# Turned maxima and outputs in the score banks, and the first attention's values in two parts behind the second and fourth head

**Profiler page.** The page is one execution under the profiler, slowest core; times in us unless marked ns, Lnnn a source line. Parts: engine busy times, 40 slices in busy tenths (PEclk is TensorE's granted clock), DMA queues, the critical chain, the costliest instruction groups (busy, mean ns, idle before and its releaser), DMA issues.

```text
span 1892.0 us, 35986 instructions
## 1 busy us (share of the span) xinstructions
PE 1808.7 (96%) x13888; PEld 1022.1 (54%) x13904; DVE 1332.2 (70%) x1914; ACT 1141.1 (60%) x2188; POOL 383.2 (20%) x435
## 2 busy tenths in 40 slices
PE   6998999999999999999888899999999999999997
PEld 5883333333333333334555555555555547888886
DVE  6878888999889999872765777777777733433333
ACT  3330788888888888887333266676667763333332
POOL 5432111100000000001111122323310102344333
PEclk9995999999999999999999699999999999999999
DMA  6594334445433333301689656675747401211110
GB/s 236 202 265 101 63 52 62 61 62 81 63 52 52 55 52 52 52 19 25 229 258 305 119 92 100 99 109 79 102 63 92 66 11 48 72 62 44 44 45 23
DMA packets 176589, 173.71 MB, mean 92 GB/s; under 512 B 80076, under 2 KB 132828, under 8 KB 174396
## 3 DMA queue, kind: packets, MB, share of 16 engines
q1 hardware_dynamic: 172860, 164.09, 44.0%
q0 software_dynamic: 1648, 5.13, 0.8%
q10 hardware_dynamic: 1936, 2.50, 0.4%
HBM read 98.85 MB, written 71.30 MB: 90 GB/s over the span
## 4 chain that ended last, share of the span: by engine, by line
PE 72%; DVE 18%; ACT 3%; issue 3%; DMA 2%; POOL 1%; SPq 1%; POOLq 0%; ACTq 0%; DVEq 0%
PE a_s L965 18%; PE a_o_ps L992 17%; DVE rmax L872 13%; PE a_ring L941 7%; PE g_gate_ps L1967 5%; PE g_down_ps L2006 5%; PE g_up_ps L1967 5%; PE r_pair_ps L536 4%; PE a_ring L979 2%; ACT a_p L814 2%; PE a_s L911 2%; PE r_v_ps L523 1%; PE f_row_ps L1522 1%; PE a_ring L911 1%; DMA k_scr<-f_parts 1%
## 5 line engine op out<-in xcount | busy, mean ns | idle before, releaser
L814 ACT ACTIVATE a_p<-a_s 128x512 f32<-128x512 f32 (+1 forms) x1632 | 869.7, 590 | 286.1 <-PE a_s L965 175.3
L872 DVE TENSOR_REDUCE rmax<-a_ring 128x1 f32<-128x1024 f32 (+3 forms) x944 | 891.4, 966 | 167.7 <-PE a_ring L941 133.1
L992 PE MATMUL a_o_ps<-a_p,v 128*32 128x256 f32 (+3 forms) x5624 | 486.6, 422 | 1.1 <-ACT a_p L814 0.5
L941 PE MATMUL a_ring<-k,q 62*128 62x512 f32 (+3 forms) x896 | 347.5, 465 | 8.9 <-DVE rmax L872 8.8
L965 PE MATMUL a_s<-q,k 64*128 64x512 f32 (+3 forms) x1132 | 350.0, 401 | 6.0 <-ACT a_p L814 2.8
L941 PE MATMUL a_ring<-a_k,a_q 62*128 62x512 f32 (+3 forms) x896 | 322.0, 431 | 0.0
L965 PE MATMUL a_s<-a_q,a_k 64*128 64x512 f32 (+3 forms) x1044 | 311.4, 390 | 3.9 <-ACT a_p L814 3.2
L965 PEld LDWEIGHTS a_s<-q,k 64*128 64x128 f32 x1132 | 171.2, 190 | 165.6 <-ACT a_p L814 128.5
L965 PEld LDWEIGHTS a_s<-a_q,a_k 64*128 64x128 f32 x1044 | 153.4, 185 | 137.8 <-ACT a_p L814 106.9
L992 PEld LDWEIGHTS a_o_ps<-a_p,v 128*32 128x32 f32 x5624 | 113.2, 108 | 207.2 <-issue 100.5
L941 PEld LDWEIGHTS a_ring<-k,q 62*128 62x128 f32 x896 | 156.9, 204 | 39.1 <-DVE rmax L872 32.2
(11 more groups left out here) (203 smaller groups left out, 2393.2 us busy)
## 6 DMA issues: line engine op xcount, KB each, us to landing
v<-v_scr SPq DMA_DIRECT2D x64, 256.0 KB, 12.6
q<-q_scr SPq DMA_DIRECT2D x108, 128.0 KB, 7.2
k<-k_scr SPq DMA_DIRECT2D x54, 256.0 KB, 9.0
a_q<-q_scr SPq DMA_DIRECT2D x96, 128.0 KB, 7.3
a_k<-k_scr SPq DMA_DIRECT2D x48, 256.0 KB, 9.3
v_scr<-r_v SPq DMA_DIRECT2D x8, 1024.0 KB, 4.4
q_scr<-r_parts SPq DMA_DIRECT2D x16, 512.0 KB, 4.1
k_scr<-r_parts SPq DMA_DIRECT2D x16, 512.0 KB, 3.4
```

Of the source, the lines that this page charges most:

```text
L814: nc.scalar.activation(probs[j % 2][:, h:h + heads, lo:hi], s_ps[n % SB][:, 0:heads * (hi - lo)].rearrange("p (n w) -> p n w", n=heads), A ...
L872: nc.vector.tensor_reduce(out, scores, AX.X, ALU.max).then_inc(ring_free, 1)
L941: last = nc.tensor.matmul(ps[:, bank, at:at + hi - lo], q[rows, qt // CT, h + i, qt % CT * P:(qt % CT + 1) * P], k[rows, h + i, lo:hi], st ...
L992: last = nc.tensor.matmul(o_ps[h * VW:(h + 1) * VW, lo:hi], va[g % VSETS][:, kt, h, :], probs[j % 2][:, h, lo:hi], start=kt == 0 and lo == ...
```

**Timings so far.**

| what | value |
|---|---|
| median of 3 executions | 1895.06 us (1890.59 to 1901.49) |
| profiled execution, its own time | 1893.85 us |
| profiled execution, span | 1892.0 us |
| busy over the span: TensorE matmul, VectorE, ScalarE, GpSimd | 96%, 70%, 60%, 20% |
| first attention, 400 to 500 us: TensorE, VectorE, ScalarE | 98.47, 90.06, 83.75 us |
| causal attention, 1200 to 1300 us: TensorE, VectorE, ScalarE | 98.90, 76.35, 70.01 us |
| granted TensorE clock, mean of the span | 0.972 of full speed |

**Computes.**

```python
def _L0_attn_ref(x, q_w, k_w, v_w, q_b, k_b, v_b, out_w, out_b):      # 16 heads of 16, S = 1024
    q, k, v = (x @ w.T + b, split into heads)
    q, k = apply_rope(q), apply_rope(k)
    probs = softmax(einsum('bhqd,bhkd->bhqk', q, k) * 16 ** -0.5)      # no mask
    return (probs @ v, heads joined) @ out_w.T + out_b

def _L0_ffn_ref(h, ln1_w, ln2_w, Wq, Wk, Wv, Wo, A, B, W_in_base, W_up_base, W_down):
    attn = causal attention of _rmsnorm(h, ln1_w), 16 heads of 16      # masked softmax
    mod = 0.1 * tanh(attn @ A)
    n = _rmsnorm(h, ln2_w)
    gate = silu(n @ W_in_base.T + mod * (n @ A) @ B)
    return h + (gate * (n @ W_up_base.T)) @ W_down.T

x = x + _layernorm(_L0_attn_ref(_layernorm(x), ...))
x = x + _layernorm(_L0_ffn_ref(_layernorm(x), ...))
```

**Patch.** Both transposes now go through the three score banks: `banks_of` puts a turn of the maxima and a turn of the output into the sequence of score pieces of a tile, and all readers of those banks, the two copies included, are counted by `exp_done`. The ring holds only score maxima (and the next stage's first products). In the first attention the maxima are turned in tile 2 of a half and the output in tile 4, where before they went through the ring at tile 0 and tile 1; in the causal one in tiles 1 and 2. The reciprocal moves from tile 3 to tile 6 in the first attention. The value products of a tile of the first attention are made behind the second and the fourth head of the next tile, and the first head of a group now has a maximum product beside it.

```diff
@@ ring_of @@
-                if i == 0 and g >= 0 and turned[0] < GROUPS:
-                    here.insert(1 if causal else 2, ("turn", *turned))
-                if i == 1 and done_before[0] >= 0:
-                    here.append(("out", *done_before))
@@ attention @@
+        TURN_AT, OUT_AT, INVERT_AT = (1, 2, 3) if causal else (2, 4, 6)
+
+        def banks_of(g, c, kt):
+            work, i = [("piece", g, c, piece) for piece in pieces_of(g, kt, c)], kt - key_tiles(c)[0]
+            if i == TURN_AT and (g, c) != halves[-1]:
+                work.insert(1 if causal else 2, ("turn", *halves[HALVES * g + c + 1]))
+            if i == OUT_AT and (g, c) != halves[0]:
+                work.insert(1 if causal else 2, ("out", *halves[HALVES * g + c - 1]))
+            return work
@@ ScalarE: copy_turned @@
-                act.wait_ge(ring_full, number + 1)
+                n = bank_number[kind, g, c]
+                act.wait_ge(s_full, n + 1)
...
-                    nc.scalar.copy(o_sb[c][:], bank_of(number)[:, 0, :]).then_inc(turned_free, 1)
+                    nc.scalar.copy(o_sb[c][:], s_ps[n % SB][:]).then_inc(exp_done, 1)
@@ TensorE @@
+            def turn(kind, g, c):
+                n = bank_number[kind, g, c]
+                if kind == "turn":
+                    pe.wait_ge(ring_free, turn_after[g, c])
+                else:
+                    pe.wait_ge(o_copied, HALVES * g + c + 1)
+                if n >= SB:
+                    pe.wait_ge(exp_done, n - SB + 1)
+                if kind == "turn":
+                    last = nc.tensor.transpose(s_ps[n % SB][0:GH * CT, 0:P], row_max[g % 2][:, c, :, :].rearrange("p h t -> p (h t)"), p.ident[:])
+                else:
+                    for t in range(CT):
+                        last = nc.tensor.transpose(s_ps[n % SB][:, t * P:(t + 1) * P], o_sb[c][:, t * P:(t + 1) * P], p.ident[:])
+                last.then_inc(s_full, 1)
@@ whole_group @@
                         for h in range(GH):
                             make_next(heads)
-                            if g + 1 < GROUPS and (c or kt or h):
+                            if g + 1 < GROUPS:
                                 make_maximum()
-                            if h % 2 == 0:
-                                if maxima[1] == 0:
-                                    make_next(maxima)
-                                if h == 0 and len(before) == 2:
-                                    weigh(*before.pop(0), (CH // 2, CH))
-                                elif h and before:
-                                    weigh(*before[-1], (0, CH // 2))
-                                if front_here and h == 0:
+                            if h % 2:
+                                for step in before:
+                                    weigh(*step, (h // 2 * (CH // 2), (h // 2 + 1) * (CH // 2)))
+                                if front_here and h == 1:
                                     maxima = begin(ring_work(g + 1, (g, c), front_here))
                                 if g + 1 == GROUPS:
                                     make_maximum()
-                        before = before + [(g, c, kt)]
-                        if g + 1 == GROUPS and not front_here:
-                            for _ in ring_work(g + 1, (g, c), here):
-                                pass
+                            if heads[1] == 0:
+                                make_next(heads)
+                        before = [(g, c, kt)]
```

More of the change, by code:

```diff
@@ L594, in attention @@
         o_copied, divided, rden_done = sem("o_copied"), sem("divided"), sem("rden_done")
-        turned_free = sem("turned_free")
         stored = [sem(f"stored{c}") for c in range(HALVES)]
@@ L650, in ring_of @@
         def ring_of(g, c):
-            done_before = (g, 0) if c else (g - 1, 1)
-            turned = (g + 1, 0) if c else (g, 1)
             units = units_of(c) if g + 1 < GROUPS else []
@@ L676, in attention @@
         first_ring = [("max", *u) for u in units_of(0)] + [("max", *u) for u in units_of(1)]
-        first_ring.insert(len(units_of(0)) + 1, ("turn", 0, 0))
         ring_number, turn_after = {}, {}
-        read = []
-        taken = copied = 0
         for where in [-1] + halves:
             for entry in first_ring if where == -1 else sum(ring_of(*where), []):
[L685 to L696, removed]
+                ring_number[where, entry] = len(ring_number)
+                if entry[0] == "max":
+                    turn_after[0 if where == -1 else where[0] + 1, entry[1] // CT] = len(ring_number)
+        last_out = len(ring_number)
         front_number = {entry[1]: n for (where, entry), n in ring_number.items() if entry[0] == "front"}
@@ L706, in bank_of @@
             return ring[first // 2][:, first % 2:first % 2 + SLOT, :]
-        piece_number, step_number, step_end = {}, {}, {}
+        TURN_AT, OUT_AT, INVERT_AT = (1, 2, 3) if causal else (2, 4, 6)
[6 more added lines that the diff above has]
+            return work
+        bank_number, step_number, step_end = {("turn", 0, 0): 0}, {}, {}
         for g, c in halves:
@@ L711, in attention @@
                 step_number[g, c, kt] = len(step_number)
[L712 to L721, removed]
+                for work in banks_of(g, c, kt):
+                    bank_number[work] = len(bank_number)
+                step_end[g, c, kt] = len(bank_number)
         def steps_until(g, c):
@@ L738, in store @@
                 else:
-                    sp.wait_ge(*read[last_out])
+                    sp.wait_ge(ring_free, last_out + 1)
                 sp.dma_start(att_scr[g, c * CH:(c + 1) * CH, :].rearrange("(t p) c -> p t c", p=P),
@@ L776, in split @@
                 n = 2 * (HALVES * g + c)
-                pool.wait_ge(*read[turn_number(g, c)])
+                pool.wait_ge(exp_done, bank_number["turn", g, c] + 1)
                 nc.gpsimd.tensor_copy(hi, whole).then_inc(split_done, 1)
@@ L793, in _ @@
             for g, c in halves:
-                for kind, *of in sum(ring_of(g, c), []):
+                for kind, *of in sum((banks_of(g, c, kt) for kt in key_tiles(c)), []):
                     if kind == "turn":
@@ L804, in _, with exps @@
         def _(act):
-            def exps(g, c, kt, between=None):
+            def exps(g, c, kt):
                 j = step_number[g, c, kt]
@@ L809, in exps @@
                     act.wait_ge(pv_done, j - 1)
[L810 to L817, removed]
+                for work in banks_of(g, c, kt):
+                    if work[0] == "piece":
+                        _, h, heads, lo, hi = work[-1]
+                        n = bank_number[work]
+                        act.wait_ge(s_full, n + 1)
+                        nc.scalar.activation(probs[j % 2][:, h:h + heads, lo:hi], s_ps[n % SB][:, 0:heads * (hi - lo)].rearrange("p (n w) -> p n w", n=heads),
+                                             ACT.Exp, scale=SCALE).then_inc(exp_done, 1)
+                    else:
+                        copy_turned(*work)
             def copy_turned(kind, g, c):
-                number = turn_number(g, c) if kind == "turn" else out_number(g, c)
-                act.wait_ge(ring_full, number + 1)
+                n = bank_number[kind, g, c]
+                act.wait_ge(s_full, n + 1)
                 if kind == "turn":
@@ L824, in copy_turned @@
                         act.wait_ge(placed[c], 32 * g)
-                    nc.scalar.copy(max_parts[c][:, 1, :].bitcast(F32), bank_of(number)[0:GH * CT, 0, 0:P]).then_inc(turned_free, 1)
+                    nc.scalar.copy(max_parts[c][:, 1, :].bitcast(F32), s_ps[n % SB][0:GH * CT, 0:P]).then_inc(exp_done, 1)
                 else:
-                    nc.scalar.copy(o_sb[c][:], bank_of(number)[:, 0, :]).then_inc(turned_free, 1)
+                    nc.scalar.copy(o_sb[c][:], s_ps[n % SB][:]).then_inc(exp_done, 1)
             def copy_o(g, c):
@@ L836, in _ @@
             copy_turned("turn", 0, 0)
-            turn_at = (0, 2) if causal else (1, 0)
             for g, c in halves:
-                turned = {entry[0]: entry for here in ring_of(g, c) for entry in here if entry[0] in ("turn", "out")}
                 for i, kt in enumerate(key_tiles(c)):
-                    exps(g, c, kt, (*turn_at[1:], *turned["turn"]) if i == turn_at[0] and "turn" in turned else
-                         (0, *turned["out"]) if i == 2 and "out" in turned else None)
+                    exps(g, c, kt)
                     if i == 0 and (g or c):
@@ L867, in maximum @@
                     dve.wait_ge(rest_done, g + 1)
-                    dve.wait_ge(ring_free, read[number][1] - 1)
+                    dve.wait_ge(ring_free, number)
                     both = row_max[g % 2][:, 1, :, :]
@@ L875, in invert @@
                 o_t = o_sb[c][:].rearrange("p (n c) -> p n c", c=VW)
-                dve.wait_ge(*read[out_number(g, c)])
+                dve.wait_ge(exp_done, bank_number["out", g, c] + 1)
                 if g:
@@ L889, in take @@
```

(52 more changed lines are left out.)

**Forecast.** With the ring freed, TensorE was to set the first attention's pace: 21.4 us a half, 0.8 less, gives 25 us over about 30 halves, plus 3 from the last group, 28 us gained; likeliest 1867 us, range 1843 to 1893.

**After the run.** The kernel now needs 1.4% less time.

| what | before | after |
|---|---|---|
| median | 1893.24 us (4 executions) | 1871.88 us (1870.19 to 1874.65, 4 executions) |
| ratio | | 0.9861, 95% interval 0.983 to 0.9891 |
| profiled execution, own time / span | 1893.85 / 1892.0 us | 1871.24 / 1869.3 us |
| half a group of the first attention | 21.79 us | 20.89 us |
| a group of the causal attention | 30.38 us | 30.62 us |

The two medians by themselves give a quotient of 0.989, near the upper end of the interval; the two profiled executions, both at a mean granted clock of 0.972, differ by 22.6 us, or 1.2%.

What follows compares the result with a forecast made beforehand.

Steps and rivals of the forecast that it cites:

- The ring as the cost in the kernel before: First attention: turns hold one of two ring slots until ScalarE reads it; VectorE idles 41.4 us in 400, some 2.2 a half.
- That the freed ring gives the gain and the new order of the value products costs some: First attention: ring freed of both turns, TensorE sets the pace at 20.6 us a half; new stalls make it 21.4.
- two stalls: First attention, per half: 0.6 us where first values wait for the copied output, 0.2 us where that copy precedes two exponentials.
- The sum of half a group: First attention: 22.2 us before (600/27); after, 19.7 + 0.27 + 0.63 = 20.6 us, with stalls 21.4, a gain of 0.8.
- the one behind the copied output: First attention: new stall of 0.6 us where the first values of a half must wait for the copied output.
- the one at the turned output: First attention: new stall of 0.2 us where the output's copy stands ahead of two exponentials.
- The first attention as a whole: First attention: 28 us gained, 25 us from about 30 halves and perhaps 3 us from the last group.
- Thirty halves: First attention: a gain of 0.8 us over each of about 30 halves, put at 25 us.
- The last group, which has no maxima: End of the first attention: this group may give 3 us.
- The loop from exponential to value product to score and back: First attention, strongest way to slower: about 2.35 of a tile's 2.47 us; if hand-overs cost more, 46 us lost, 1913 us.
- The hand-overs: Within the first attention's loop: if 0.3 us more than read, each of 256 tiles lasts about 0.18 us longer.
- I count nothing for the causal attention: Second attention: TensorE as busy as before and the turn of the maxima later, so no gain or loss counted.

**Why the prediction came out right, and where it did not.**

The kernel went from 1893.24 to 1871.88 us, a ratio of 0.9861 (the medians alone give 0.989); 1867 us was forecast, with a range of 1843 to 1893. The time and the direction came out, the cost of the ring was read rightly, and the sum was partly luck: the causal attention was wrongly put at nothing, and terms of the first attention missed in both directions and cancelled.

**Main cause.** In the first attention half a group (512 queries of four heads) takes 20.89 us in place of 21.79, and the stage ends 28.5 us earlier. Two things together do this. The turned maxima and outputs (turned by TensorE transposes) no longer hold one of the two ring slots that VectorE's maxima go through. And the turns cost TensorE nothing beyond their own 0.21 and 0.59 us, because they stand between a value product and a whole run of two score/maximum pairs, and because no exponential comes late. With the turns moved to the score banks alone, half a group took 21.47 us; with the order of the value products changed alone, 21.64; with the turns in the score banks, the old order, and the order's two effects put in by other means (a third buffer for the exponentials, turns moved beside a value product), 20.96 us. The turns also moved two and three tiles later in each kernel that has them in the score banks; what that does by itself was not run.

**The ring as the cost in the kernel before: right.** It was read from 41.4 us of VectorE idle in 400 us. After the change 24.6 us are left, and with the new order but the turns left in the ring VectorE still waited 0.82 us behind each. VectorE's reductions were 36.5% of the chain of waits from 400 to 440 us and are not on it after. The shares of that view, of the kernel before and then of the one after:

```profile
by line: DVE rmax L872 36.5%; PE a_s L965 25.3%; PE a_o_ps L992 23.3%; PE a_ring L941 5.7%; issue 4.4%; PE a_ring L979 3.1%; PE a_ring L972 1.3%; DVE rden L879 0.6%
```

```profile
by line: PE a_s L949 48.4%; PE a_o_ps L978 42.2%; PE a_s L965 2.9%; ACT a_p L798 2.1%; issue 1.6%; ACT o L817 1.2%; PE a_ring L920 1.1%; PE a_s L962 1.0%
```

**That the freed ring gives the gain and the new order of the value products costs some: wrong as a mechanism.** The prediction let TensorE set the pace as soon as the ring was free, and counted the new order only as two stalls. The turns in the score banks with the old order give 0.31 of the 0.90 us. There a turn in the midst of two score/maximum pairs cost about 0.2 us more than beside a value product (0.79 against 0.59 us for the output), and another 0.15 us went at the turn of the maxima to a first exponential that had waited for its buffer (0.55 us, and 0.40 with a third buffer). The new order removes both, and lets the first head of a group have its maximum beside it, 0.2 us a group.

**The sum of half a group: its difference nearly right, both of its ends too long.** Half a group was put at 22.2 us before and 21.4 after, and took 21.79 and 20.89. The first is too long by 0.4 us because 600 us were divided by a count of 27 waits, which cuts off part of a half at the edges. The second is too long by 0.5 us for another reason, its stalls: the one behind the copied output was put at 0.6 us and is 0.34, the one at the turned output was put at 0.2 us and is none. That the two errors nearly cancel, and leave 0.8 us forecast against 0.90 measured, is luck. As measured, 16 steps of TensorE (two score/maximum pairs and the value product behind them) of 1.233 us each, the two turns and one stall are 16 x 1.233 + 0.21 + 0.59 + 0.34 = 20.87 us.

**The first attention as a whole: 28 us forecast, 28.5 measured, in part by luck.** Thirty halves were to give 25 us (30 x 0.8 is 24) and gave 26.9. The last group, which has no maxima, was to give 3 us and gave 0.3: its two halves took 24.14 and 18.53 us before, 24.11 and 18.26 after, from one copy of the output to the next. And 1.35 us, which no term stands for, were won before the first exponential (188.73 us before, 187.38 after).

**The loop from exponential to value product to score and back, as the way to a slower kernel: it does not set the pace, as the forecast had it.** It was put at 2.35 of the 2.47 us of a tile. The tile still takes 2.46 us; a tile's four exponentials end at 408.46 us, the value product that needs them starts at 408.73, and ScalarE waits 0.2 us a tile for scores. The hand-overs themselves were not measured.

**"I count nothing for the causal attention": the step that failed.** The reason given was that TensorE is as busy as before and the turn of the maxima comes later. A steady causal group took 30.62 us in place of 30.38, which over the 13 alike groups is 3.2 us. With the old turning put back there a group took 30.38 us again, and with the maxima turned one tile earlier, still in a score bank, 30.41. So it is the turn in a score bank at that place: TensorE's scores wait 10.0 us in all for the exponential that frees their bank, 5.0 with the earlier turn and 4.7 in the kernel before.

From the first attention's end to the causal attention's end the profiled execution lost 5.9 us, and that is why the whole gained 22.6 us between the profiled executions and not 28. Beside the 3.2 us, 1.9 fell between the outputs of the first halves of the last two groups (33.15 us before, 35.07 after), where the granted clock of the kernel after was 0.83 for 10 us. The remaining 0.8 us, 0.6 of them ahead of the first causal output, were not traced. These 2.7 us are not shown to be the change's: the same old causal attention took 676.5 to 687.6 us over this stretch in seven kernels. By the medians the gain is 21.4 us, 6.6 less than forecast; the time missed by only 4.9 us because the kernel before, too, was measured 1.8 us faster than the 1895.06 us that the forecast started from.

**What to carry to other kernels.**

When a shared ring starves an engine, moving the guests to another set of banks is half of the job: read what the moved work costs where it lands, from one run of work to the next, not from its own length. In a pipeline of pairs that run side by side, put odd work at the seams of the runs, and let nothing that frees its bank be late. Two parts of a change that each give little can give twice as much together, so run each alone before you call one of them the cause.

**What the runs showed of the hardware.**

In the first attention a score and a maximum product run side by side. The timeline of the kernel after shows one such pair start at 400.10 and 400.11 us and the next at 400.44:

```profile
400.10 0.50 PE L949 MATMUL a_s<-q,k 64*128 64x512 f32 x1
...
400.11 0.50 PE L920 MATMUL a_ring<-a_k,a_q 62*128 62x512 f32 x1
...
400.44 0.39 PE L949 MATMUL a_s<-q,k 64*128 64x512 f32 x1
400.44 0.39 PE L920 MATMUL a_ring<-a_k,a_q 62*128 62x512 f32 x1
```

Two such pairs take 0.66 us, from the first start to the value product behind them (401.64 to 402.30 us). The Trainium skill's page "TensorEngine Tiling (Array Packing)", section "Key Properties", says that different tiles of the array can load weights and multiply in parallel; the trace agrees.

I had not expected TensorE's clock to fall near the end of a nearly full stage. In the causal attention's last group, where no maxima stand beside the scores, the granted clock differs between the kernels' profiled executions, also between those with the very same causal attention. The windows of that stretch (us, busy time and count of PE, PEld, DVE, ACT, POOL, then the granted clock, DMA share, GB/s) of the kernel with the turns in the score banks of the first attention, the old order of the value products and the old causal attention:

```profile
1505.00:1515.00 10.00, 9.65 (x82) 4.37 (x82) 8.34 (x16) 7.04 (x15) 0.62 (x1) 1.00 0.06 15
1515.00:1525.00 10.00, 9.48 (x81) 6.20 (x77) 2.60 (x6) 4.56 (x11) 0.72 (x2) 0.86 0.01 3
1525.00:1535.00 10.00, 10.00 (x43) 6.27 (x46) 1.64 (x3) 3.15 (x6) 0.62 (x1) 0.50 0.06 15
1535.00:1545.00 10.00, 9.68 (x46) 3.58 (x39) 0.00 (x0) 5.43 (x10) 0.00 (x0) 0.50 0.00 0
```

and of the changed kernel:

```profile
1499.00:1509.00 10.00, 9.93 (x92) 5.92 (x91) 5.87 (x11) 5.00 (x11) 0.00 (x0) 1.00 0.00 0
1509.00:1519.00 10.00, 9.37 (x56) 5.18 (x55) 1.37 (x3) 6.10 (x13) 0.98 (x3) 0.83 0.02 5
1519.00:1529.00 10.00, 9.12 (x63) 3.82 (x60) 0.94 (x2) 7.44 (x15) 0.99 (x2) 1.00 0.05 13
```

Between the outputs of the first halves of the last two causal groups it took 33.1 and 33.2 us in the two executions that kept the full clock of 2.4 GHz (the kernel before, and the one with the score banks, a third buffer and the turns beside a value product), 35.1 in the changed kernel, and 39.6 in the first of the two kernels above, where the clock stood at 1.2 GHz for 20 us. The Trainium skill's page "TensorE: Matmul & The Clock Gate", section "What's actually happening", names these two levels; the 0.50 and 1.00 of the rows agree. PE looks as busy at half the clock, since its instructions last longer: the counts in brackets (46 and 43 against 81) tell it, and not the busy time. What sets the clock off was not found. The executions of one kernel differ in it too: of 14 more of the kernel before, the fastest, 1891.86 us, had a mean granted clock of 0.974, and the slowest, 1907.75 us, one of 0.964. So two kernels whose causal attentions differ by 3.2 us in their steady part can't be told apart by whole times that scatter over 10 us.
